# Two-layer graph network: upper 16-bit halves by converting transfers of GpSimd

**Profiler page.** One profiled execution on the slowest core, in us unless ns is written; L12 is line 12 of the kernel. 1 busy time (PEld: TensorE's weight loads), 2 busy tenths in 40 slices (PEclk: granted clock), 3 DMA queues, 4 the chain that ended last, 5 costly groups with the idle time before them and its releaser, 6 DMA issues.

```text
span 1138.7 us, 19695 instructions
## 1 busy us (share of the span) xinstructions
PE 1088.6 (96%) x6933; PEld 669.5 (59%) x6933; DVE 883.0 (78%) x981; ACT 685.2 (60%) x719; POOL 373.4 (33%) x188
## 2 busy tenths in 40 slices
PE   7779789999999989989999999999999999999988
PEld 2235445555555545456666666666666666666677
DVE  6769598888883327888788888888888888889870
ACT  6976577878676443365466466466466466465373
POOL 0011022220231111044345345345344344344474
PEclk9899999999999999999999999999999999999999
DMA  9512324244231121210002002002002002002010
GB/s 329 164 64 103 130 77 165 93 149 166 82 104 38 56 93 47 84 38 19 19 28 84 18 28 83 18 28 83 18 28 83 18 28 83 18 28 64 0 37 19
DMA packets 66649, 80.13 MB, mean 70 GB/s; under 512 B 4016, under 2 KB 50480, under 8 KB 66608
## 3 DMA queue, kind: packets, MB, share of 16 engines
q1 hardware_dynamic: 26816, 50.74, 13.5%
q10 hardware_dynamic: 39792, 28.84, 7.8%
HBM read 66.98 MB, written 12.58 MB: 70 GB/s over the span
## 4 chain that ended last, share of the span: by engine, by line
issue 67%; POOL 22%; PE 5%; ACT 3%; DVE 2%; POOLq 1%; DMA 0%; DVEq 0%; ACTq 0%
POOL region L392 18%; POOL region L380 3%; POOL region L377 2%; PE ps L1412 1%; PE ps L1413 1%; PE ps L1414 1%; ACT region L861 1%; ACT v_lo L845 1%; PE ps L1183 1%; PE ps L1188 0%; DVE region L421 0%; PE ps L1186 0%; DVE region L475 0%; ACT region L850 0%; DMA region<-in_adj_cols 0%
## 5 line engine op out<-in xcount | busy, mean ns | idle before, releaser
L392 POOL TENSOR_TENSOR region<-region 128x1024 f16<-128x1024 f32 x128 | 295.4, 2308 | 400.8 <-ACT region L1143 400.7
L1142 ACT ACTIVATE region<-region 128x1024 f16 (+1 forms) x128 | 135.2, 1056 | 291.5 <-DVE region L752 282.6
L1412 PE MATMUL ps<-v_hi,region 128*128 (+1 forms) x1024 | 280.8, 274 | 4.4 <-ACT region L1155 4.4
L1414 PE MATMUL ps<-v_hi,region 128*128 (+1 forms) x1024 | 280.2, 274 | 0.0
L1413 PE MATMUL ps<-v_lo,region 128*128 (+1 forms) x1024 | 279.7, 273 | 0.0
L1397 PE MATMUL ps<-region,kT_hi 128*128 (+1 forms) x1024 | 263.7, 380 | 7.7 <-DVE region L717 4.1
L1238 PE MATMUL ps<-region 128*128 128x512 fp8e4 x1024 | 230.0, 382 | 12.6 <-DVE region L475 10.2
L717 DVE SCALAR_TENSOR_TENSOR region<-region,ps 128x512 f32 (+2 forms) x256 | 168.7, 681 | 58.4 <-PE ps L1397 54.8
L730 DVE TENSOR_TENSOR region<-region 128x1024 f32<-128x1024 f32 x112 | 178.1, 1590 | 18.7 <-DVE region L717 13.4
L1238 PEld LDWEIGHTS ps<-region 128*128 128x128 f16 x1024 | 99.7, 98 | 131.9 <-DVE region L475 12.9
L1397 PEld LDWEIGHTS ps<-region,kT_hi 128*128 (+1 forms) x1024 | 100.1, 98 | 110.5 <-issue 11.4
(11 more groups left out here) (119 smaller groups left out, 1041.6 us busy)
## 6 DMA issues: line engine op xcount, KB each, us to landing
region<-in_adj_cols SPq DMA_DIRECT2D x64, 256.0 KB, 4.8
region<-in_adj ACTq DMA_DIRECT2D x64, 256.0 KB, 2.7
region<-in_adj SPq DMA_DIRECT2D x28, 512.0 KB, 3.4
x_scratch<-region ACTq DMA_DIRECT2D x8, 512.0 KB, 2.6
q_scratch<-region ACTq DMA_DIRECT2D x8, 512.0 KB, 4.1
region<-q_scratch SPq DMA_DIRECT2D x8, 512.0 KB, 4.2
region<-x_scratch SPq DMA_DIRECT2D x8, 512.0 KB, 3.3
out<-region SPq DMA_DIRECT2D x8, 512.0 KB, 3.0
```

The costliest lines, as they stand in the source:

```text
L392: nc.gpsimd.tensor_tensor(p_lo[:, slot], p_f[:, slot % 2], p_hi[:, slot], ALU.subtract).then_inc(p_ready, 1)
L1142: nc.scalar.activation(p_hi[:, slot], place, ACT.Exp)
L1412: nc.tensor.matmul(acc[:, e, 0:D + 1], hi, v_hi[:, tile, 0:D + 1], start=first, stop=False)
L1414: last = nc.tensor.matmul(acc[:, e, 0:D + 1], lo, v_hi[:, tile, 0:D + 1], start=False, stop=final)
```

**Timings so far.**

| What | Value |
|---|---|
| Time, median of 3 | 1143.32 us |
| The profiled execution: time, span | 1140.53 us, 1138.7 us |
| TensorE, VectorE, ScalarE, GpSimd busy | 96%, 78%, 60%, 33% of the span |
| Mean granted TensorE clock | 0.992 |
| VectorE busy from 45 to 55 us, 55 to 65 us | 9.53, 9.79 us |
| TensorE busy from 45 to 55 us, 55 to 65 us | 9.15, 6.41 us |
| TensorE busy from 75 to 90 us, 90 to 105 us | 14.65, 15.00 us |
| ScalarE's table loads | 1.28 us at 4.42 us, 1.28 us at 17.51 us |
| Transfers from 10 to 15 us, 35 to 45 us | 376, 195 GB/s |

**Computes.**

```python
h = jnp.maximum(_layernorm(x, axis=-1), 0.0)
# layer 0: the mean of the first 16 neighbours of each row (padded), then a two-layer MLP
_, idx = jax.lax.top_k(adj.astype(jnp.float32), 16)
hidden = h + jnp.sum(h[idx], axis=1) / 16
x = x + jax.nn.relu(hidden @ W1 + b1) @ W2 + b2
# layer 1: masked attention over all rows
h = jnp.maximum(_layernorm(x, axis=-1), 0.0)
q, k, v = h @ Wq.T, h @ Wk.T, h @ Wv.T
attn = softmax(where(adj.T, q @ k.T, -1e30), axis=1)
x = x + where(adj.T, attn, 0.0) @ v
```

**Change tried.** GpSimd issues twelve transfers that convert float32 to float16 on the way. Five read the weights from HBM and write their upper halves; VectorE's conversions of the weights go, its subtractions stay. Seven read a normalized chunk in SBUF and write its upper half, for the first seven chunks of FIRST; the eighth keeps ScalarE's copy. At most two of the seven are open at a time, by two semaphores. VectorE's low halves wait for these transfers. ScalarE begins with a square root of the constant column, whose result is not used. The order of the remaining operations on each engine is as before.

```diff
@@ FIRST
+CAST = 7
@@ semaphores
-        consts_ready, w_hi, w_lo = sem("consts_ready"), sem("w_hi"), sem("w_lo")
+        consts_ready, w_lo = sem("consts_ready"), sem("w_lo")
+        w_hi = [sem(f"w_hi{n}") for n in range(5)]
+        h_cast = [sem(f"h_cast{u}") for u in range(2)]
@@ gpsimd, after the constants and ahead of the loop of post(b)
+            for n, w in enumerate((W1, W2, Wq, Wk, WvT)):
+                pool.dma_start(w_split[n][0], w.rearrange("(c p) n -> p c n", p=P)).then_inc(w_hi[n], 16)
+
+            for i in range(CAST):
+                pool.wait_ge(ln0_h_done, i + 1)
+                if i >= 2:
+                    pool.wait_ge(h_cast[i % 2], 16 * (i // 2))
+                c = FIRST[i]
+                pool.dma_start(h_hi[:, c * E:(c + 1) * E, :], h_f[i % LN]).then_inc(h_cast[i % 2], 16)
+
             pool.wait_ge(b_loaded, 32)
@@ vector
             def split_h(i):
-                dve.wait_ge(h_hi_ready, i + 1)
+                if i < CAST:
+                    dve.wait_ge(h_cast[i % 2], 16 * (i // 2 + 1))
+                else:
+                    dve.wait_ge(h_hi_ready, i - CAST + 1)
...
             def w_low(n):
                 dve.wait_ge(w_loaded[n], 16)
-                nc.vector.tensor_copy(w_split[n][0], w_f[n]).then_inc(w_hi, 1)
-                dve.wait_ge(w_hi, n + 1)
+                dve.wait_ge(w_hi[n], 16)
                 nc.vector.tensor_tensor(w_split[n][1], w_f[n], w_split[n][0], ALU.subtract).then_inc(w_lo, 1)
@@ scalar
             act.wait_ge(dve_consts, 1)
+            nc.scalar.activation(std[:, LN, 0:1], eps_col[:], ACT.Sqrt)
...
                 last.then_inc(ln0_h_done, 1)
+                f = FIRST[i]
+                if i < CAST:
+                    return
                 act.wait_ge(ln0_h_done, i + 1)
-                f = FIRST[i]
                 nc.scalar.copy(h_hi[:, f * E:(f + 1) * E, :], h_f[i % LN]).then_inc(h_hi_ready, 1)
```

**Outcome.** About level: a run takes 0.4% more time than it did.

The kernel became slower: 1146.08 us (median of 16 runs, 1143.03 to 1149.45) against 1141.83 us for the kernel before on the same chips (16 runs, 1138.18 to 1144.36). The ratio is 1.004, with a 95% interval of 1.0027 to 1.0052, so 3 to 6 us.

What follows compares the result with a forecast made beforehand. VectorE was taken to set the pace in the first 75 us. Table loads and conversions gained, chunk transfers cost: 0.4 us lost at 4.9 us each, 2.1 gained at 3.4; the middle, 0.8 us gained, gave 1142.5 us, range 1138.8 to 1146.8.

Steps and rivals of the forecast that it cites:

- largest chance on no change: Whole kernel: within 0.2% of the time before had chance 0.42, against faster 0.30 and slower 0.28.
- 4.9 us per chunk transfer: Between feature chunk and low half: a plain 512 KB load's 3.4 us plus about 1.5 us for other traffic.
- the prediction's own sum: Up to VectorE's seventh low half: high half there at 68.7 us against 68.34 before, 0.4 us lost.
- the middle between it and 3.4 us: Between 0.4 us lost and 2.1 us gained, with a little from the later conversions: a gain of 0.8 us.
- forecast 0.8 us later: VectorE's second low half: second chunk done at 37.3 us, its high half at 42.2, so VectorE starts 0.8 us later.
- The two conversions of weights: VectorE, ahead of the seventh low half: two conversions of 0.69 us, each with a wait, go and win back 1.4 us.
- Table loads: ScalarE's counting stage: two table loads of 1.28 us go, giving back some 2.0 of 2.56 us.
- its strongest risk: Saturating 1.75 MB of weights delay column chunks, GpSimd transfers take 6 us: seventh low half about 4 us late, 1147 us.
- The later conversions: Near 93 us: three smaller weight conversions, about 2 us, go while TensorE is busy throughout, so little counted.

**Why the prediction was wrong.**

The prediction was a gain of 0.8 us on the 1143.32 us then known (1142.5 us, range 1138.8 to 1146.8) with the largest chance on no change. The kernel became 0.4% slower (ratio 1.004, interval 1.0027 to 1.0052; 1146.08 us against 1141.83). The time lies inside the range, near its upper end; the direction was wrong.

**Main cause.** VectorE computes the low half of each feature chunk and needs the chunk's upper half for it. Each upper half, a ScalarE copy of 1.04 us before, became a transfer that VectorE has to wait for and that runs beside SyncE's loads. The first two landed 5.7 and 6.3 us after their issue, at a point where VectorE has nothing else to do: from ScalarE's start on the first chunk to VectorE's second low half it took 6.24 us before the change and 10.67 after. With the chunk transfers undone alone, the kernel took 1139.02 us, faster than before (0.9983, interval 0.997 to 0.9995); with them alone, the weights converted as before, it took 1143.38 us (1.0018, interval 1.0004 to 1.0032). With them alone and SyncE's later loads held back for some microseconds, the first two took 3.3 and 2.8 us instead of 5.4 and 8.4, and the kernel 1140.37 us (0.9984, interval 0.9967 to 1.0001). So most of the length comes not from the conversion but from its company. The rest is its own: even with the loads held back, that stretch took 7.18 us, 0.94 more than with copies, so the chunk transfers were no gain there either.

**The step that failed: 4.9 us per chunk transfer.** It was built from the median of 28 adjacency loads over the whole span, 3.4 us, plus 1.5 us for the traffic. By that price the prediction's own sum lost 0.4 us at the seventh chunk; the forecast of a gain came from taking the middle between it and 3.4 us, which would have gained 2.1 us. The trace of the kernel before has the price of 512 KB at that place, in the stretch from 34 to 50 us alone (KB each, median us to landing):

```profile
region<-in_adj SPq DMA_DIRECT2D x2, 512.0 KB, 8.5
region<-in_x SPq DMA_DIRECT2D x1, 512.0 KB, 7.4
```

The changed kernel's first four chunk transfers, issued from 36 to 45 us, took 5.7 to 7.6 us, the last three, issued from 55 us on, 3.8 to 4.4; the first two with SyncE's loads out of the way took about 3. The one number was too low for the crowded stretch, where VectorE waits at once; for the last transfer it was nearly right (4.73 us from the chunk's end to the low half). A second term failed with it: the overlap of VectorE's seventh low half with GpSimd, 1.77 us, was put at nothing (below).

**The sum, term by term,** at the start of TensorE's seventh chunk, 3.76 us later than before (73.38 against 69.62). VectorE's second low half was forecast 0.8 us later and came 2.95 later (44.38 against 41.43): 1.7 us of the difference are the second transfer (6.63 us from the chunk's end to the low half, not 4.9), the rest a chunk that was finished 0.45 us later than forecast. VectorE's operations from there to its work on the weights ran 0.36 us shorter. The two conversions of weights that went gave back 1.37 us, as forecast (1.4). The wait for the last transfer added 0.77. The seventh low half was held up by GpSimd for 1.77 us, which was not forecast at all. 2.95 - 0.36 - 1.37 + 0.77 + 1.77 = 3.76. The prediction's sum had 0.4 us here by the price of 4.9; about half of what it missed is the second low half, the other half GpSimd.

**Table loads.** Forecast: 2.0 of the 2.56 us that ScalarE's two loads of function tables take, in the stage that counts neighbours, come back. ScalarE's first chunk began 1.48 us earlier (33.71 against 35.19). Without the weight transfers it began 2.70 us earlier (32.49), so they ate 1.2 us: TensorE waited 0.43 and 1.16 us for column chunks that it had not waited for before. This is the loss that the prediction named as its strongest risk, and with it went transfers of 6 us. Its 1147 us were close to what was measured, but partly by luck: it had the seventh low half start about 4 us late, and that started 1.99 us late (70.33 against 68.34); nearly all the rest is the overlap with GpSimd below.

**The later conversions.** The prediction counted little for the 2 us of weight conversions near 93 us, because TensorE is busy there. That was right, and even little was too much: the shift was 3.76 us at 73 us and 3.74 at 222 us.

**Not forecast: GpSimd and VectorE in each other's way.** GpSimd's first addition, of a bias to the residual input, started 0.45 us ahead of VectorE's seventh low half, which then took 2.99 us; with the addition held back it took 1.23 us. Before the change the order was the other way round: the low half started at 68.34 us, 0.41 us first, and took 1.22 us, and the addition took 3.02 us instead of 2.36:

```profile
68.75 3.02 POOL L377 TENSOR_TENSOR region<-region 128x1024 f32<-128x1024 f32 x1 [65.39 <-DVE region L482]
```

The Trainium skill says in "SBUF — State Buffer", section "Who interferes with whom", that a VectorE instruction with two SBUF inputs contends with a GpSimd instruction that reads SBUF, and that issue order decides which of two contending operations blocks. This case's traces agree, in both orders.

What turned the order round is the wait for the last transfer. The addition is released by VectorE's subtraction for the second weight and starts 0.3 us after that ends. In the four traced kernels in which the seventh low half did not wait for a transfer (before the change, with the weight transfers alone, and with the chunk transfers alone, with and without SyncE's loads held back), it began 0.4 us ahead of the addition and took 1.22 us. Where it waited 0.77 us (the change) or 0.95 us (the first two chunks copied by ScalarE again), it began 0.45 and 0.63 us behind and took 2.99 and 2.80 us. So a wait of 0.77 us cost 2.54, and the 1.37 us that the conversions gave back were lost here: with VectorE sooner at the end of its weights, the last transfer came too late.

The Trainium skill gives in "DMA: Bandwidth & Descriptors", section "Anatomy of one DMA — SWDGE (gpsimd) path", a fit of 2.0 us plus bytes over 436e3 for a transfer issued by GpSimd. Worked out from it, as an estimate, a chunk transfer takes 3.2 us by the 512 KB it reads and 2.6 us by the 256 KB it writes. The 2.8 and 3.3 us with SyncE held back agree; the 5.4 and 8.4 us next to SyncE's loads don't. The Trainium skill says on the same page, section "SWDGE vs HWDGE vs iDMA", that each transfer engine takes turns between the queues of the software path and of the hardware path. By that one transfer would be long beside the other; the fall from 8.4 to 2.8 us fits that, but no run here separates it from other forms of sharing, so how the transfers share stays open.

**What to carry to other kernels.**

Price a new transfer by transfers of its size in the stretch where it will run, not by the median over the kernel: the same 512 KB took 3 us with little else moving and 5 to 10 us next to loads that were not urgent. Moving work from a busy engine to a transfer pays where the consumer has other work to do meanwhile (the weights here), and costs where it waits at once (the first chunks); what is queued for later by another engine is then part of the price and can be held back. Compare even the best price with what the transfer replaces: 3 us is more than a copy of 1.04 us on an engine that has the time. And an operation that starts earlier or later than before can meet another engine's access to the same memory: look at what will run beside it. Two parts of a change need not add: the weight transfers were a gain without the chunk transfers and none with them.

**What the runs showed of the hardware that was not expected.**

- A GpSimd addition and a VectorE subtraction with operands in SBUF ran almost one after the other, whichever began first: 2.99 instead of 1.22 us for VectorE, or 3.02 instead of 2.36 us for GpSimd.
- The profile counts a converting transfer by what it writes: 2.75 MB for all twelve, though 5.5 MB of float32 are read (3.67 MB of chunks and 1.84 MB of weights). While the weights moved, from 10 to 15 us, the rate shown was 265 GB/s, 376 before the change, with the transfer engines no less full (1.21, and 1.07 before).
- TensorE idles for 2.6 to 3.3 us ahead of the attention's scores, and in the traced executions went on at different speed. Before the change the first four matmuls took 1.02 us, after it 1.86 us, and with two copies put back 1.86 us: the granted clock from 420 to 460 us was 1.00, 0.96 and 0.91 of full speed, so part of that stretch ran at the lower of the clock's two levels (1.2 instead of 2.4 GHz). The lag behind the kernel before grew from 3.87 us at 420 us to 5.32 at 1076 us after the change, and from 1.67 to 5.77 with the two copies, in stretches that neither touches. Why the clock differs stays open; there is one trace of each kernel. The times of the kernel before alone reach from 1137.5 to 1144.9 us.
